# Early expert weights in pieces between row stores, splits ahead of routing steps, zero tails on both sides of a load

### What is the reference?

```python
x = x + L0_xattn(layernorm(x), ctx)      # 8 heads of 64, 64 keys, masked
x = x + L0_ffn(layernorm(x))             # 8 experts, top 1, capacity 640, relu
x = x + L1_xattn(layernorm(x), ctx)      # 16 heads of 64, 64 keys
x = x + L1_ffn(layernorm(x))             # 8 experts, top 2:
#   gate_scores = softmax(x @ Wg); (s, idx) = top_k(gate_scores, 2); s /= s.sum() + 1e-8
#   for the two chosen: out += s * ((silu(x @ W11[e]) * (x @ W12[e])) @ W2[e])
```

### Which lines change?

The up weights of slots 0 and 1 are loaded in four pieces of 512 KB each, one after each of the stores of tiles 23 to 30, with the rows and down weights between; slot 2's load comes whole after the last store. The last tile's transposes and logits use another PSUM bank. Transposes and splits for slot 2 come earlier, the down product of slot 0 waits for one logits copy fewer, and VectorE's small routing and plan steps are placed behind the splits and spread over more slots. Of the eight zero tails, four are issued ahead of slot 7's load and four behind it.

```diff
+    def x_bank(u):
+        return T_BANK + 1 if layer == 1 and u == NT - 1 else X_BANK
+    def logit_bank(u):
+        return T_BANK + 1 if layer == 1 and u == NT - 1 else O_BANK
...
                 e.dma_start(out_t[:, t, :], p.x[:, t, 0:D]).then_inc(s_store[t % 4], 16)
-                if t == 3 * NT // 4:
-                    behind.early_loads(e)
-                if t == NT - 2:
-                    behind.load_up(e, 2, 0)
+                behind.early_loads(e, t)
...
-    def tails(e):
+    def tails(e, experts):
...
+                elif t > NT + 1:
+                    return
                 some(k, t)
...
+    PIECES = 4
+    EARLY_AT = 3 * NT // 4 - 1
...
-    def early_loads(q):
-
-        rows_from.need(q, rows_from.s_pa, rows_from.EARLY_TABLE)
-        rows_from.need(q, rows_from.s_sim, 3 * NT // 4)
-        load_up(q, 0, 0)
-        rows_from.early_landed(q)
-        load_x(q, 0, 0)
-        load_w2(q, 0, 0)
-        load(q, 1, 1)
+    def early_loads(q, t):
+        if t == EARLY_AT:
+            rows_from.need(q, rows_from.s_pa, rows_from.EARLY_TABLE)
+            for i in range(2):
+                early[i] = entry(q, 0, i, IDLE_ROW), entry(q, 1, i, E - 1)
+            rows_from.need(q, rows_from.s_sim, 3 * NT // 4)
+            rows_from.early_landed(q)
+        for i in range(2):
+            c = t - EARLY_AT - 4 * i
+            if 0 <= c < PIECES:
+                r, e = early[i]
+                j, w = c // 2, c % 2
+                q.dma_start(up_w[i][:, j, w, :, :].rearrange("p c f -> p (c f)").bitcast(F32),
+                            p.up1[e, :, j, w, :]).then_inc(s_w[i], 16)
+                if c == 1:
+                    load_x(q, i, i, r)
+                if c == 3:
+                    load_w2(q, i, i, e)
+        if t == NT - 2:
+            early[2] = entries(q, 2)
 
     def sync(q):
-        load_x(q, 2, 0)
-        load_w2(q, 2, 0)
+        load(q, 2, 0, early[2])
         for i in range(3, EARLY - 1):
             load(q, i, i % 2)
-        rows_from.tails(q)
+        rows_from.tails(q, range(0, E // 2))
         load(q, EARLY - 1, 1)
+        rows_from.tails(q, range(E // 2, E))
         rows_from.rows_landed(q)
         rows_from.tails_landed(q)
         load(q, EARLY, 0)
...
         elif t == NT:
-            for m in range(3):
+            for m in range(FC):
                 up(q, 1, 1, m)
         elif t == NT + 1:
-            up(q, 1, 1, 3)
+            transposes(q, 2, 0)
...
-        if t == NT + 1:
-            transposes(q, 2, 0)
-        elif t == NT + 2:
-            rows_from.need(q, rows_from.s_lg, NT)
+        if t == NT + 2:
+            rows_from.need(q, rows_from.s_lg, NT - 1)
             down(q, 0, 0)
...
         elif t == NT + 1:
-            hidden_lo(q, 0, 0, 2)
             hidden(q, 1, 0)
-            hidden_lo(q, 0, 0, 3)
+            v_split_x(q, 2)
+            hidden(q, 1, 1)
             meta(q, 1, 1).more(NM)
         elif t == NT + 2:
-            hidden(q, 1, 1)
-            more(2)
             hidden(q, 1, 2)
+            more(4)
+            hidden_lo(q, 1, 1, 0)
+            more(4)
+            hidden(q, 1, 3)
+            more(4)
             v_split_w2(q, 1, 1)
-            more(2)
-            hidden_lo(q, 1, 1, 0)
-            hidden(q, 1, 3)
-            more(2)
-            v_split_x(q, 2)
             hidden_lo(q, 1, 1, 1)
         elif t == NT + 3:
...
             place(q, 1, 1)
+            more(8)
...
                 if is_int(i):
-                    rest(4)
+                    rest(2)
...
             for m in (2, 3):
                 hidden_lo(q, i, par, m)
+            if is_int(i):
+                rest(2)
```

More of the change, by code:

```diff
@@ L629, in scatters @@
         return [u for u in range(r, NT, RING) if layer == 0 or u >= EARLY_TILES]
-    def tails(e):
+    def tails(e, experts):
         need(e, s_zero, 1)
         need(e, s_tb, PLAN_STEPS)
-        for j in range(E):
+        for j in experts:
             r = e.value_load(tail_i[0:1, j:j + 1], min_val=0, max_val=IDLE_ROW - T1)
@@ L687, in tensor @@
                 for c in range(KC):
-                    mm = e.transpose(ps[:, X_BANK, 256 + c * P:256 + (c + 1) * P],
+                    mm = e.transpose(ps[:, x_bank(t - 2), 256 + c * P:256 + (c + 1) * P],
                                      rows2(t - 2)[:, c * P:(c + 1) * P], p.ident[:, :])
@@ L725, in tensor @@
                 for c in range(KC):
-                    mm = e.matmul(ps[:, O_BANK, LOGITS], xfT[:, c, :], wr[:, c, :], start=(c == 0), stop=(c == KC - 1))
+                    mm = e.matmul(ps[:, logit_bank(t - 2), LOGITS], xfT[:, c, :], wr[:, c, :], start=(c == 0), stop=(c == KC - 1))
                 mm.then_inc(s_lgp, 1)
@@ L760, in scalar @@
                 need(e, s_xfT, t - 1)
-                e.activation(flat(xfT[:, :, :]), ps[:, X_BANK, 256:512], ACT.Copy).then_inc(s_xfTc, 1)
+                e.activation(flat(xfT[:, :, :]), ps[:, x_bank(t - 2), 256:512], ACT.Copy).then_inc(s_xfTc, 1)
             if ahead and t in ahead.KV_AT:
@@ L1041, in vector @@
                 a, b = GROUPS[g]
-                e.tensor_copy(lg[:, (g % 2) * G + t - 3 - a, :], ps[:, O_BANK, LOGITS]).then_inc(s_lg, 1)
+                e.tensor_copy(lg[:, (g % 2) * G + t - 3 - a, :], ps[:, logit_bank(t - 3), LOGITS]).then_inc(s_lg, 1)
                 if t - 3 == b - 1:
@@ L1445, in land, with weights_in @@
             eng.sem_inc(p.s_land, 1)
+    PIECES = 4
+    EARLY_AT = 3 * NT // 4 - 1
+    early = {}
+    def weights_in(i):
+        return 16 * nth(i) + 16 * (PIECES - 1)
     def entry(q, row, i, top):
@@ L1475, in load_x, with entries, load @@
                     d1[bass.ds(r, T1), :].rearrange("(c p) d -> p c d", p=P)).then_inc(s_x[par], 16)
-    def load(q, i, par):
-        r, e, new = entry(q, 0, i, IDLE_ROW), entry(q, 1, i, E - 1), changed(q, i)
+    def entries(q, i):
+        return entry(q, 0, i, IDLE_ROW), entry(q, 1, i, E - 1), changed(q, i)
+    def load(q, i, par, known=None):
+        r, e, new = known or entries(q, i)
         load_x(q, i, par, r)
@@ L1525, in up @@
             q.wait_ge(s_xTlo, i + 1)
-            q.wait_ge(s_w[par], 16 * nth(i))
+            q.wait_ge(s_w[par], weights_in(i))
         wait(q, s_hf, i * FC + m - 3)
@@ L1626, in scalar_mid @@
         elif t == NT + 1:
-            silu(q, 1, 1)
+            s_split_x(q, 2)
+            silu(q, 1, 2)
             s_split_w2(q, 1, 1)
+            silu(q, 1, 3)
         elif t == NT + 2:
[L1630 to L1635, removed]
+            for m in range(FC):
+                hidden_hi(q, 1, 1, m)
     def scalar_end(q, t):
@@ L1645, in scalar_end @@
             silu(q, 1, 0)
-        elif t == NT + 1:
-            silu(q, 1, 2)
+            silu(q, 1, 1)
     def scalar(q):
@@ L1723, in vector_end @@
             hidden_lo(q, 0, 0, 0)
+            hidden_lo(q, 0, 0, 1)
             v_split_w2(q, 0, 0)
-            hidden_lo(q, 0, 0, 1)
+            hidden_lo(q, 0, 0, 2)
+            hidden_lo(q, 0, 0, 3)
         elif t == NT + 1:
-            hidden_lo(q, 0, 0, 2)
             hidden(q, 1, 0)
-            hidden_lo(q, 0, 0, 3)
+            v_split_x(q, 2)
+            hidden(q, 1, 1)
             meta(q, 1, 1).more(NM)
         elif t == NT + 2:
-            hidden(q, 1, 1)
-            more(2)
             hidden(q, 1, 2)
-            v_split_w2(q, 1, 1)
-            more(2)
-            hidden_lo(q, 1, 1, 0)
-            hidden(q, 1, 3)
-            more(2)
-            v_split_x(q, 2)
+            more(4)
[3 more added lines that the diff above has]
+            more(4)
+            v_split_w2(q, 1, 1)
             hidden_lo(q, 1, 1, 1)
```

### What did one profiled run look like?

The page is one execution under the profiler, slowest core; times in us unless marked ns, Lnnn a source line. Parts: engine busy times, 40 slices in busy tenths (PEclk is TensorE's granted clock), DMA queues, the critical chain, the costliest instruction groups (busy, mean ns, idle before and its releaser), DMA issues.

```text
span 1113.6 us, 25196 instructions
## 1 busy us (share of the span) xinstructions
PE 1043.3 (94%) x7872; PEld 973.8 (87%) x7872; DVE 734.0 (66%) x2247; ACT 675.7 (61%) x2491; POOL 526.5 (47%) x527
## 2 busy tenths in 40 slices
PE   6999999799999999889999999797989999999994
PEld 4688888699999999559999989687989999999994
DVE  6778886444444443767777797477757777767673
ACT  2788886444444443569999998654435545455451
POOL 1346776433333332336578887465324343334333
PEclk9999999899999999899999999898999999999997
DMA  9920001666666657201112225257997977498532
GB/s 311 338 76 24 29 27 46 240 220 223 223 229 224 222 191 240 90 10 39 39 63 77 69 72 217 84 189 265 316 363 229 309 187 240 86 345 284 102 61 29
DMA packets 96427, 184.58 MB, mean 166 GB/s; under 512 B 12114, under 2 KB 74452, under 8 KB 92884
## 3 DMA queue, kind: packets, MB, share of 16 engines
q1 hardware_dynamic: 78964, 156.37, 40.0%
q0 software_dynamic: 17376, 27.15, 11.3%
HBM read 159.46 MB, written 63.34 MB: 200 GB/s over the span
## 4 chain that ended last, share of the span: by engine, by line
PE 76%; DVE 7%; DMA 6%; ACT 4%; issue 2%; POOL 2%; SPq 2%; DVEq 0%; ACTq 0%; POOLq 0%
PE psum L1533 17%; PE psum L1244 10%; PE psum L1261 10%; PE psum L701 10%; PE psum L720 10%; PE psum L1546 7%; PE psum L673 3%; ACT L_prob L775 3%; DMA E_up_w<-up 2%; DMA out<-x 2%; PE psum L390 2%; PE psum L726 2%; PE psum L688 1%; PE psum L1514 1%; DVE L_m_lo L442 1%
## 5 line engine op out<-in xcount | busy, mean ns | idle before, releaser
L1533 PE MATMUL psum<-E_xT_hi,E_up_w 128*128 128x256 f32 x1248 | 228.2, 282 | 8.7 <-DVE E_xT_lo L1681 6.7
L775 ACT ACTIVATE L_prob<-psum,L_neg_max 128x64 f32<-128x64 f32 x768 | 228.5, 361 | 4.8 <-DVE L_neg_max L1061 4.7
L1776 POOL DMA_INDIRECT out<-E_y,E_dest x78 | 128.4, 1647 | 214.0 <-DMA out<-E_y,E_dest 118.9
L1533 PEld LDWEIGHTS psum<-E_xT_hi,E_up_w 128*128 128x128 f32 x1248 | 196.4, 192 | 9.9 <-DVE E_xT_lo L1681 7.1
L775 ACT ACTIVATION_READ_ACCUMULATOR L_prob<-psum,L_neg_max 128x1 f32 x768 | 194.9, 256 | 0.0
L1533 PE MATMUL psum<-E_xT_lo,E_up_w 128*128 128x256 f32 x624 | 175.4, 281 | 0.0
L1614 ACT ACTIVATE E_sg<-psum 128x256 f32<-128x256 f32 x156 | 59.5, 383 | 156.9 <-PE psum L1533 155.5
L1533 PEld LDWEIGHTS psum<-E_xT_lo,E_up_w 128*128 128x128 f32 x624 | 119.7, 192 | 0.0
L809 POOL TENSOR_TENSOR L_prob<-L_prob,L_rcp 128x512 f32<-128x512 f32 (+1 forms) x64 | 94.3, 1474 | 44.2 <-DVE L_rcp L1027 42.4
L720 PE MATMUL psum<-L_n_hi,L_pT_hi 128*128 128x256 f32 x384 | 107.2, 279 | 3.4 <-DVE L_pT_lo L1068 3.4
L1302 ACT ACTIVATE E_h_hi<-psum 128x256 fp32r<-128x256 f32 (+1 forms) x128 | 55.6, 437 | 85.8 <-PE psum L1244 85.8
(11 more groups left out here) (225 smaller groups left out, 3078.4 us busy)
## 6 DMA issues: line engine op xcount, KB each, us to landing
E_up_w<-up SPq DMA_DIRECT2D x39, 2048.0 KB
E_w<-in_w SPq DMA_DIRECT2D x39, 512.0 KB
E_w<-in_w SPq DMA_DIRECT2D x16, 1024.0 KB, 7.1
E_xin<-rows SPq DMA_DIRECT2D x39, 260.0 KB, 4.1
E_raw<-in_w SPq DMA_DIRECT2D x16, 512.0 KB, 6.9
up<-E_raw_hi SPq DMA_DIRECT2D x16, 512.0 KB, 5.9
up<-E_raw_lo SPq DMA_DIRECT2D x16, 512.0 KB, 3.6
rows<-zero SPq DMA_DIRECT2D x8, 640.0 KB, 14.1
```

Source lines behind the costliest of these rows:

```text
L775: last = e.activation(prob[q][:, h * KEYS:(h + 1) * KEYS], scores_ps(t)[:, h * KEYS:(h + 1) * KEYS], ACT.Exp, bias=nmx[:, q, h, :], accum_ ...
L1533: mm = q.matmul(bank, up_w[par][:, half, w, c, m * P:(m + 1) * P], x[:, c, :], start=(k == 0), stop=(k == 3 * KC - 1))
L1776: q.indirect_dma_start(p.out[:, :], bass.IndirectOffsetOnAxis(ap=dest[:, par, c, :], axis=0), y[:, par, c, :], None, compute_op=ALU.add).t ...
```

### What were the times without the change?

| | |
|---|---|
| time, median of 3 | 1121.91 us (1117.06 to 1123.24) |
| the profiled execution | 1115.32 us, its span 1113.6 us |
| busy in the span: TensorE, VectorE, ScalarE, GpSimd | 94%, 66%, 61%, 47% |
| busy of TensorE from 694 to 701 us, and its clock | 1.39 us, 0.83 |
| from 740 to 756 us, the same, and VectorE | 11.54 us, 0.89; 11.68 us |
| from 756 to 772 us, the same | 11.50 us, 0.84; 13.39 us |
| from 806 to 815 us, TensorE, DMA | 4.93 us, 0.81; share 1.06, 349 GB/s |
| from 842 to 876 us, the same | 34.00 us, 1.00; share 0.74, 211 GB/s |
| up matmuls of one slot further on | 5.44 us (x48) |
| issue of slot 8's row load | 811.26 us |

### Did it help?

Change in run time: -0.76%.

The changed kernel takes 1112.81 us against 1121.5 us (medians of 20 runs each): ratio 0.9924, 95% interval 0.9909 to 0.994. That is 8.7 us less. The two traced executions lie closer together, 1112.53 us (span 1110.8) against 1115.32 us (span 1113.6): the traced one of before is under all 20 of its timed runs (1117.06 to 1125.87). So the traces are read here stage by stage, and the sizes come from the medians; between the two traces only 2.8 of the 8.7 us can be followed.

The account below looks back on a forecast made before the run. The prediction took TensorE to bound the kernel nearly everywhere, with waits at the hand-over from the second attention to the top-2 experts. 8 + 3 + 7 + 1 = 19 us off 1121.9 gave 1103 us, range 1096 to 1112.

Parts of the forecast that it names:

- the store freed from behind the early loads: Attention: with quarter pieces after each store, the 7.1 us wait and slow scores behind a 13.90 us store go; about 8 us.
- the last store: End of the stores: it no longer stands behind slot 2's weights; some 2 us, and 1 us of low clock.
- VectorE's reordering: End of the attention: earlier splits, an earlier down product and fewer plan steps in slots 2 and 3 recover 7 us.
- the dealt tails: Slot 7: four tails behind its load end a 4.1 us wait, nearly all given back at slot 8; 1 us.
- some 11: End of the attention: the loss in us ordered by VectorE, of which 7 us were counted as recoverable.
- The strongest way to the other side: Queue waits hold stores back, slot 2's weights come late, drained queue before slot 8 costs 8 us or more; about 1124 us.

Follow-up runs that it names:

- the run with eight in a row: The changed kernel with all eight tails again ahead of slot 7's load and the eight last scatters left back to back: 1107.85 us, ratio 0.9876.

### Why was the prediction only half right?

The prediction was 1103 us, in a range of 1096 to 1112, as a sum of 19 us: 8 for the store freed from behind the early loads, 3 for the last store, 7 for VectorE's reordering, 1 for the dealt tails. Measured were 1112.8 us, 8.7 us less than before. The direction was right, and the time lies just outside the range. **The main cause of the outcome is one gain and one loss. The loads in pieces, alone, made the kernel 12.5 us faster (1108.96 against 1121.49 us). The tails behind slot 7's load took 5 us back: with all tails ahead of it the changed kernel fell from 1112.8 to 1107.9 us, and moving them alone on the kernel before made that 7.3 us slower (1128.81 us).** By these medians the 8.7 us are made up, to 0.1 us, of 12.5 for the loads, 1.1 for VectorE's reordering beside them, and 5.0 lost to the tails, against 11, 7 and +1 in the sum: the forecast missed by 6 us at the tails and by as much at the reordering.

**The stores: right in mechanism and nearly in size.** The forecast was that ScalarE's wait for a row's store, one of which took 13.90 us behind the whole early loads, would go, for 8 + 3 = 11 us. In the changed trace the longest store took 5.1 us, TensorE's waits of this kind fell from 9.8 to 0.8 us, and the last attention iteration came 7.75 us earlier. The pieces with slot 2's load behind the last store, alone, brought 12.5 us in the medians; in the traces that run was 6.4 us faster than the kernel before, so half of the 12.5 can't be followed there.

**The tails: the first step that failed.** The forecast saw that slot 8's load must wait for the last tail, and that this tail now comes behind slot 7's 2.8 MB; it then said that TensorE's wait of 4.1 us for slot 7's rows goes, that nearly all of this is given back at slot 8, and counted +1 us. The wait fell only to 2.5 us, and two things were wrong in the rest. First, slot 8's weights coming "as late as before" can't be neutral when all that stands ahead has come 8 us earlier: slot 8's load was issued at 813.01 us (811.26 before), and the lead of 10.4 us at slot 7 was 1.75 us at slot 8. A fixed time in a kernel whose front has moved is a loss of the whole move. Second, the DMA engines were taken as full throughout, so that order would matter little. They weren't: the queue stood 12.3 us waiting for the tails (2.8 before), the DMA share fell to 0.55 from 811 to 815 us, and only then did slot 8's load begin, which took 9.26 us more for its up weights. With the tails ahead of slot 7 the wait was 2.3 us and slot 8's load was issued at 802.98 us. The Trainium skill ("DMA: Bandwidth & Descriptors", section "Queues, rings and completion order") says that each DMA engine takes a ring's descriptors in ring order, and that a semaphore increment "lands only after every earlier write from that SDMA engine". By that rule the completion of a small transfer issued behind 2.8 MB comes after the bytes ahead of it; the trace agrees: the last tail landed at 810.84 us, when slot 7's up matmuls, which need the rows and up weights of those 2.8 MB, had begun at 805.49. The four tails ahead of slot 7's load took 11.1 us to land (median), the four behind it 13.0; in the kernel before, with all eight ahead, it was 9.0 us.

**The reordering: right at first, then half lost or more; the second step that failed.** The forecast was 7 us from splits ahead of routing steps, out of "some 11"; the two losses that it named add up to 9.7 us (a wait of 6.7, and 8.44 instead of 5.44 us for slot 3's up matmuls). The wait for VectorE's low parts did fall, from 6.7 to 0.6 us, and beside the pieces slot 3 began 6.4 us earlier than without the reordering (759.84 against 766.26). But slot 4 began only 3.6 us earlier, and in medians the reordering was worth 1.1 us beside the pieces and 5.6 us alone. What ate it wasn't in the forecast at all: slot 2's down product, now run while GpSimd issued eight row scatters back to back, took 7.7 us instead of 3.0, in short pieces, with VectorE and ScalarE standing too. That loss isn't the scatters' alone: in the kernel before, the same eight stood in a row while VectorE was busy 3.83 and 3.79 of 4 us and a down product ran whole in 3.1 us. With a quarter of slot 4's up weights loaded the stall stayed (8.2 us at a DMA share of 0.37 to 0.40), so it isn't the load's bytes. With the scatters dealt out in twos between the adds, and all tails ahead of slot 7, it went (3.0 us), and the kernel took 1101.96 us instead of 1107.85.

**The strongest way to the other side** was named as a queue that holds stores back while it waits for the early table and scatters, and a drained queue before slot 8 that costs 8 us or more. The first half didn't happen: the queue's one wait for early scatters was 2.7 us, and the stores around it kept their spacing of 7.2 us (673.98, 681.25, 688.49). The second half did, at 5.0 us in the medians and 6.8 us in the traces from slot 5 to slot 8. It should have been in the sum and not in the rival, since the sum's own sentence described it.

**Not settled.** Why the engines stood in slot 2's down product is open: the eight scatters in a row, the adds held up behind them and the new order were all there each time, and no run parts the first two. Late loading of instructions is another candidate, and the traces speak against it, as far as they show these loads: in the changed kernel with all tails ahead the queues of instruction loads moved nothing from 760 to 776 us, and the stall lasted from 766 to 774. "SBUF — State Buffer" of the Trainium skill (section "SBUF: two separate sides") says that only VectorE and GpSimd contend for a port, and TensorE and ScalarE never wait for one. By that rule a port lock would stop VectorE alone at first hand; no run here shows which resource it is, and TensorE stood with it. Open too is why the traced execution of before was 6 us faster than its median, and with it where half of the pieces' 12.5 us lies. A part may be the stretch in which the kernel with the tails alone, the same code up to there, fell 4.2 us behind that trace; with one trace of each this isn't shown.

### What carries over to other kernels?

When work is moved on a queue with a completion wait behind it, ask when the *last* thing waited for will land, and what large transfer now stands ahead of it: here 1 MB of zero tails behind 2.8 MB of weights made the queue stand 12.3 us instead of 2.8. Judge every such fixed point against the time line as it will be after the other parts of the change have moved it, not against the old one. Break long early loads into pieces between the small transfers that someone waits for (12.5 us here), and where all engines stand beside a long row of indirect transfers from GpSimd, try dealing the row out between its other work (some 5 us here, with the cause still open).

### What did the runs show of the hardware that was not expected?

- While GpSimd issued eight indirect scatters in a row (each 0.96 to 1.23 us, 0.30 us between), TensorE's matmuls came in short pieces (24 of them in 7.7 us instead of 3.0), VectorE was busy 0.97 of 4 us and ScalarE 0.85 of 4, though the profile names no one that TensorE waited for. The longest idle time of VectorE (3.0 us) has no name either, and ScalarE began the last two of slot 3's silus at 771.51 and 772.10 us, when the up matmuls that they read had ended at 765.76. It was so in the four kernels with the new order and the eight in a row, and not from 748 to 776 us once those scatters were dealt out in twos. In the three kernels with the old order VectorE was busy 3.76 to 3.86 of 4 us in the middle of the same row. With the last scatters apart, the eight of tiles 24 to 27 still stood in one row, from 736 to 746 us, and TensorE was busy 0.58 of 4 us from 740 to 744: a wait of 1.6 us is put down to ScalarE, the next, of 2.6 us, to no one.
- After such a stall the clock falls: it was granted at 0.67 of full from 772 to 776 us in the run with eight in a row, and at 1.00 in every window from 748 to 776 us with the scatters apart.
